# Places by a scan, an earlier shared product, and a new order on GpSimd in an attention and mixture-of-experts kernel

**Profiler page.** The page is one execution under the profiler, slowest core; times in us unless marked ns, Lnnn a source line. Parts: engine busy times, 40 slices in busy tenths (PEclk is TensorE's granted clock), DMA queues, the critical chain, the costliest instruction groups (busy, mean ns, idle before and its releaser), DMA issues.

```text
span 470.4 us, 9610 instructions
## 1 busy us (share of the span) xinstructions
PE 359.3 (76%) x2526; PEld 298.0 (63%) x2526; DVE 237.7 (51%) x941; ACT 237.6 (51%) x737; POOL 215.4 (46%) x281
## 2 busy tenths in 40 slices
PE   0666799987899579396446227999999999998991
PEld 0344457665667357274325216999998998898980
DVE  1323455766577275858245632554545444444540
ACT  1546677686377456042210005666666655556650
POOL 2422323244623762577641730554545454444552
PEclk9877889999599798779556556999999999999997
DMA  6992111222100110112110224233424242423110
GB/s 208 322 315 84 45 46 46 72 64 91 48 22 11 70 39 24 58 58 89 68 52 12 104 71 138 86 101 114 127 83 124 78 119 70 126 78 104 50 36 0
DMA packets 34792, 40.60 MB, mean 86 GB/s; under 512 B 5394, under 2 KB 29342, under 8 KB 34613
## 3 DMA queue, kind: packets, MB, share of 16 engines
q1 hardware_dynamic: 28756, 27.12, 19.5%
q0 software_dynamic: 5984, 12.87, 7.8%
HBM read 23.19 MB, written 18.53 MB: 89 GB/s over the span
## 4 chain that ended last, share of the span: by engine, by line
PE 34%; issue 21%; DVE 13%; POOL 8%; DMA 7%; SPq 7%; ACT 6%; another core or an unknown queue 1%; POOLq 1%; DVEq 0%; ACTq 0%
SPq L220 5%; POOL out L919 4%; DMA got<-scratch 3%; PE bank L290 3%; POOL scratch L867 3%; PE bank L302 3%; DMA out<-y_sb,got 3%; PE bank L374 3%; PE bank L326 2%; PE bank L384 2%; ACT normed L487 2%; PE bank L427 2%; PE bank L259 2%; PE bank L368 2%; PE bank L267 2%
## 5 line engine op out<-in xcount | busy, mean ns | idle before, releaser
L919 POOL DMA_INDIRECT out<-y_sb,got x91 | 88.3, 970 | 98.0 <-DVE y_sb L762 47.6
L867 POOL DMA_INDIRECT scratch<-rec,spot x64 | 63.6, 995 | 56.7 <-DVE hot L627 23.9
L831 DVE SCALAR_TENSOR_TENSOR hid<-bank,got,act 128x128 f32<-128x128 f32 x182 | 55.7, 347 | 66.5 <-PE bank L412 48.0
L563 ACT ACTIVATE act<-bank,got 128x128 f32<-128x128 f32 x182 | 56.9, 364 | 54.6 <-PE bank L408 36.0
L408 PE MATMUL bank<-w,gT 128*128 x364 | 60.5, 290 | 1.8 <-issue 1.3
L427 PE MATMUL bank<-w,hT 128*128 x364 | 57.0, 279 | 1.4 <-issue 0.6
L412 PE MATMUL bank<-w,gT 128*128 x364 | 56.3, 278 | 0.0
L408 PEld LDWEIGHTS bank<-w,gT 128*128 128x128 f32 x364 | 48.5, 194 | 5.6 <-issue 4.0
L427 PEld LDWEIGHTS bank<-w,hT 128*128 128x128 f32 x364 | 47.7, 191 | 3.3 <-issue 2.6
L412 PEld LDWEIGHTS bank<-w,gT 128*128 128x128 f32 x364 | 48.8, 195 | 0.0
L499 ACT ACTIVATE gT<-bank 128x128 f32<-128x128 f32 x91 | 25.2, 277 | 44.8 <-PE bank L402 43.2
(11 more groups left out here) (162 smaller groups left out, 637.5 us busy)
## 6 DMA issues: line engine op xcount, KB each, us to landing
got<-scratch SPq DMA_DIRECT2D x91, 132.0 KB
rec<-x SPq DMA_DIRECT2D x16, 256.0 KB, 3.6
ctx_in<-ctx_t SPq DMA_DIRECT2D x16, 256.0 KB, 2.8
scratch<-blank SPq DMA_DIRECT2D x1, 3696.0 KB, 13.2
w<-w_exp SPq DMA_DIRECT2D x1, 1536.0 KB, 9.3
out<-y_sb,got POOLq DMA_INDIRECT x91
scratch<-rec,spot POOLq DMA_INDIRECT x64
mask_sb<-mask SPq DMA_DIRECT2D x1, 512.0 KB, 5.9
```

Of the source, the lines that this page charges most:

```text
L563: ac.activation(act[i % 3][:, e, :], up_banks[i % 2][:, tile_at(e)], ACT.Silu, scale=got[i // 4 % SLOTS][:, i % 4, S_AT + e:S_AT + e + 1]) ...
L831: dve.scalar_tensor_tensor(hid[i % 3][:, e, :], gate_banks[i % 2][:, tile_at(e)], got[i // 4 % SLOTS][:, i % 4, Q_AT + e:Q_AT + e + 1], ac ...
L867: pool.indirect_dma_start(scratch, bass.IndirectOffsetOnAxis(spot[:, t:t + 1], 0), rec[:, t, :], None, bounds_check=PAIRS * REGION - 1, oo ...
L919: pool.indirect_dma_start(out, bass.IndirectOffsetOnAxis(got[q % SLOTS][:, i % 4, ID_AT:ID_AT + 1].bitcast(U32), 0), y_sb[q % SLOTS][:, i ...
```

**Timings so far.**

| | before |
|---|---|
| time, median of 3 runs | 475.02 us (471.82 to 476.99) |
| profiled execution, own time | 472.09 us |
| its span in the trace | 470.4 us |
| busy: PE, PE weight load | 359.3, 298.0 us |
| busy: VectorE, ScalarE, GpSimd | 237.7, 237.6, 215.4 us |
| granted TensorE clock, mean | 0.874 |

**Computes.**

```python
x = x + tanh(g_xattn) * xattn(layernorm(x), ctx, ctx, mask, Wq, bq, Wk, bk, Wv, bv)  # softmax attention, 64 keys
x = x + tanh(g_ffn) * ffn(layernorm(x), ...)

def ffn(x, gate_w, w1, w2, w3, sw1, sw2, sw3, expert_bias):
    scores = sigmoid(xf @ gate_w.T)                       # 8192 tokens x 8 experts
    _, sel = top_k(scores + expert_bias, 2)
    top_scores = take_along_axis(scores, sel, axis=1)
    # per chosen expert e:  r = x * top_score;  (silu(r @ w1[e].T) * (r @ w3[e].T)) @ w2[e].T * top_score
    shared = silu(xf @ sw1.T) * (xf @ sw3.T) @ sw2.T
    return shared + the two experts' results at each token
```

**Change tried.** Each batch's places now come from one scan and three products. The one-hot categories lie category by category (28 x n instead of n x 28); a scan along the tiles of each category, restarted by a pattern of ones and zeros, gives the sum up to and including each tile; ones times this sum minus the lower triangle (with its diagonal) times the one-hot gives the tokens ahead, and one product adds the running counts of the batches before. The batches become fewer and larger, and are placed early in their step on TensorE and VectorE. The shared network's last product moves from the end of a step to just behind the scores, and its addition on VectorE ahead of the hidden product. GpSimd issues two scatters between spreading and inverting, and up to three behind the inversion.

```diff
@@ -49,10 +49,11 @@
 STEPS = GROUPS + 8
 NORM_STEPS = GROUPS + 5
 
-ROUTES = [(0, 2, (8, 9, 10)), (2, 5, (11, 12, 13)), (5, 8, (14, 15, 16)), (8, 10, (16, 16, 17)), (10, 12, (18, 18, 19)),
-          (12, 14, (20, 20, 21)), (14, 15, (21, 21, 22)), (15, 16, (22, 22, 23))]
+ROUTES = [(0, 4, (10, 11, 12)), (4, 8, (14, 15, 16)), (8, 11, (17, 18, 19)), (11, 13, (19, 19, 20)), (13, 15, (21, 21, 22)),
+          (15, 16, (22, 22, 23))]
 ROUTE_OPS = 28
-ONE_HOT, ROUTED = 22, 28
+COUNTED, ROUTED = 23, 28
+SIZES = sorted({TILES * (hi - lo) for lo, hi, _ in ROUTES})
 MOST = TILES * max(hi - lo for lo, hi, _ in ROUTES)
@@ -60,11 +61,13 @@
 
     plan, ready = {}, []
     for s in range(STEPS):
+        early = ready[:2] if s < NORM_STEPS else []
+        ready = ready[len(early):]
         for b, (lo, hi, parts) in enumerate(ROUTES):
             if parts[2] == s:
                 ready += [(b, t) for t in range(TILES * lo, TILES * hi)]
-        n = 5 if s < GROUPS + 2 else len(ready)
-        plan[s], ready = ready[:n], ready[n:]
+        n = 3 if s < NORM_STEPS - 1 else len(ready)
+        plan[s], ready = (early, ready[:n]), ready[n:]
     return plan
@@ -113,8 +116,9 @@
         ident, ones = sb("ident", [P, P]), sb("ones", [P, P])
-        before, upto = sb("before", [P, P]), sb("upto", [P, P])
-        ones_r, before_r = sb("ones_r", [P, P], F32R), sb("before_r", [P, P], F32R)
+        minus, upto = sb("minus", [P, P]), sb("upto", [P, P])
+        ones_r, minus_r = sb("ones_r", [P, P], F32R), sb("minus_r", [P, P], F32R)
+        restart = {n: sb(f"restart{n}", [P, PAIRS * n]) for n in SIZES}
         own_half, gate_own = sb("own_half", [P, PAIR]), sb("gate_own", [P, PAIR])
@@ -140,9 +144,10 @@
         cat = sb("cat", [P, MOST])
-        cat_hot, taken = ring("cat_hot", 2, [MOST, PAIRS], F32R), sb("taken", [P, MOST, PAIRS])
+        cat_hot, so_far = ring("cat_hot", 2, [PAIRS * MOST], F32R), ring("so_far", 2, [PAIRS * MOST], F32R)
+        taken = sb("taken", [P, PAIRS * MOST])
         place = sb("place", [P, MOST])
-        part, running = sb("part", [P, PAIRS]), sb("running", [P, PAIRS], F32R)
+        running = sb("running", [P, PAIRS], F32R)
         spot = sb("spot", [P, ALL_TILES], U32)
@@ -330,18 +335,15 @@
             def find_places(b):
                 lo, hi, _ = ROUTES[b]
                 n = TILES * (hi - lo)
-                one_hot = cat_hot[b % 2]
-                at = side_bank[:, :n * PAIRS].rearrange("p (t c) -> p t c", t=n)
-                pe.wait_ge(route_made, ROUTE_OPS * b + ONE_HOT)
+                by_cat = lambda ap: ap[:, :n * PAIRS].rearrange("p (c t) -> p c t", t=n)
+                at = by_cat(side_bank)
+                pe.wait_ge(route_made, ROUTE_OPS * b + COUNTED)
                 if b == 0:
                     pe.wait_ge(split_made, 2)
-                done = pe.matmul(at, before_r[:, :], one_hot[:, :n, :], start=True, stop=False)
-                for t in range(n - 1):
-                    later = n - 1 - t
-                    done = pe.matmul(at[:, t + 1:, :], ones_r[:, :], one_hot[:, t:t + 1, :].to_broadcast([P, later, PAIRS]),
-                                     start=False, stop=(b == 0 and later == 1))
+                done = pe.matmul(at, minus_r[:, :], by_cat(cat_hot[b % 2]), start=True, stop=False)
+                done = pe.matmul(at, ones_r[:, :], by_cat(so_far[b % 2]), start=False, stop=(b == 0))
                 if b:
-                    done = pe.matmul(at, ones_r[:, :], running[:, :].unsqueeze(1).to_broadcast([P, n, PAIRS]), start=False, stop=True)
+                    done = pe.matmul(at, ones_r[:, :], running[:, :].unsqueeze(2).to_broadcast([P, PAIRS, n]), start=False, stop=True)
                 done.then_inc(pos_done, 1)
@@ -436,6 +438,9 @@
                     attend(s - 4)
+                for b, (_, _, parts) in enumerate(ROUTES):
+                    if parts[2] == s:
+                        find_places(b)
                 if 1 <= s <= GROUPS:
@@ -445,6 +450,8 @@
                     make_scores(s - 2)
+                if 7 <= s < GROUPS + 7:
+                    shared_down(s - 7)
                 if 6 <= s < GROUPS + 6:
@@ -452,11 +459,6 @@
                     shared_gate(s - 6)
-                if 7 <= s < GROUPS + 7:
-                    shared_down(s - 7)
-                for b, (_, _, parts) in enumerate(ROUTES):
-                    if parts[2] == s:
-                        find_places(b)
             count_all()
@@ -665,24 +667,29 @@
                                          rec[:, tiles, S_AT:S_AT + 2], ALU.mult, ALU.mult).then_inc(route_made, 1)
                 if b >= 2:
                     dve.wait_ge(pos_done, b - 1)
-                full = [P, n, PAIRS]
-                dve.tensor_tensor(cat_hot[b % 2][:, :n, :], cat_low.unsqueeze(1).to_broadcast(full),
-                                  cat[:, :n].unsqueeze(2).to_broadcast(full), ALU.is_equal).then_inc(route_made, 1)
+                full = [P, PAIRS, n]
+                by_cat = lambda ap: ap[:, :n * PAIRS].rearrange("p (c t) -> p c t", t=n)
+                dve.tensor_tensor(by_cat(cat_hot[b % 2]), cat_low.unsqueeze(2).to_broadcast(full),
+                                  cat[:, :n].unsqueeze(1).to_broadcast(full), ALU.is_equal).then_inc(route_made, 1)
+                dve.wait_ge(route_made, past + 22)
+                if b == 0:
+                    dve.wait_ge(restart_made, 2 * len(SIZES))
+                dve.tensor_tensor_scan(so_far[b % 2][:, :n * PAIRS], restart[n][:, :], cat_hot[b % 2].bitcast(F32)[:, :n * PAIRS], 0.0,
+                                       ALU.mult, ALU.add).then_inc(route_made, 1)
 
             def place_tokens(b):
                 lo, hi, _ = ROUTES[b]
                 n, past = TILES * (hi - lo), ROUTE_OPS * b
-                one_hot = cat_hot[b % 2][:, :n, :].bitcast(F32)
+                last = so_far[b % 2].bitcast(F32)[:, :n * PAIRS].rearrange("p (c t) -> p c t", t=n)[:, :, n - 1]
                 dve.wait_ge(pos_done, b + 1)
-                dve.tensor_tensor(taken[:, :n, :], one_hot, side_bank[:, :n * PAIRS].rearrange("p (t c) -> p t c", t=n),
+                dve.tensor_tensor(taken[:, :n * PAIRS], cat_hot[b % 2].bitcast(F32)[:, :n * PAIRS], side_bank[:, :n * PAIRS],
                                   ALU.mult).then_inc(route_made, 1)
-                dve.reduce_sum(part[:, :], one_hot.rearrange("p t c -> p c t"), X).then_inc(route_made, 1)
+                if b:
+                    dve.tensor_tensor(running[:, :], running[:, :].bitcast(F32), last, ALU.add).then_inc(route_made, 1)
+                else:
+                    dve.tensor_copy(running[:, :], last).then_inc(route_made, 1)
                 dve.wait_ge(route_made, past + 24)
-                dve.reduce_sum(place[:, :n], taken[:, :n, :], X).then_inc(route_made, 1)
-                if b:
-                    dve.tensor_tensor(running[:, :], running[:, :].bitcast(F32), part[:, :], ALU.add).then_inc(route_made, 1)
-                else:
-                    dve.tensor_copy(running[:, :], part[:, :]).then_inc(route_made, 1)
+                dve.reduce_sum(place[:, :n], taken[:, :n * PAIRS].rearrange("p (c t) -> p t c", t=n), X).then_inc(route_made, 1)
                 dve.wait_ge(route_made, past + 26)
@@ -784,13 +791,16 @@
                     norm_stats(s)
+                for b, (_, _, parts) in enumerate(ROUTES):
+                    if parts[2] == s:
+                        place_tokens(b)
                 if 2 <= s < GROUPS + 2:
...
                     dve.wait_ge(ones_made, 1)
-                    dve.wait_ge(tri_made, 2)
+                    dve.wait_ge(tri_made, 3)
                     dve.tensor_copy(ones_r[:, :], ones[:, :]).then_inc(split_made, 1)
-                    dve.tensor_copy(before_r[:, :], before[:, :]).then_inc(split_made, 1)
+                    dve.tensor_copy(minus_r[:, :], minus[:, :]).then_inc(split_made, 1)
                     dve.wait_ge(iota_made, 6)
@@ -803,17 +813,15 @@
                                              ALU.mult, ALU.add).then_inc(split_made, 1)
+                if 7 <= s < GROUPS + 7:
+                    shared_result(s - 7)
                 if 6 <= s < GROUPS + 6:
                     shared_hidden(s - 6)
-                if 7 <= s < GROUPS + 7:
-                    shared_result(s - 7)
                 for b, (_, _, parts) in enumerate(ROUTES):
...
                         weigh_pair(b)
-                    if parts[2] == s:
-                        place_tokens(b)
             count_tiles()
@@ -873,6 +881,7 @@
             pool.memset(ones[:, :], 1.0).then_inc(ones_made, 1)
+            pool.memset(minus[:, :], -1.0).then_inc(tri_made, 1)
             pool.memset(own_half[:, :], 1.0).then_inc(own_made, 1)
@@ -882,8 +891,9 @@
             pool.wait_ge(ones_made, 1)
-            pool.affine_select(out=before[:, :], in_=ones[:, :], compare_op=ALU.is_gt, fill=0.0, base=0, pattern=[[1, P]],
```

(17 more changed lines are left out.)

**Effect.** Faster: a run takes 3.7% less time than it did.

| | before | after |
|---|---|---|
| time, median of 10 runs each | 475.3 us | 457.95 us (451.98 to 463.87) |
| ratio after to before | | 0.9626, 95% interval 0.9563 to 0.9689 |
| profiled execution, own time; span | 472.09; 470.4 us | 456.16; 454.4 us |
| busy PE, VectorE, GpSimd | 359.3, 237.7, 215.4 us | 348.0, 231.3, 217.3 us |
| first gather begins (its row numbers are loaded) | 280.17 us | 262.56 us |

The ratio compares the means of those runs that lie within 1.5% of the fastest run of the same kernel, so it is not quite the quotient of the medians.

What follows compares the result with a forecast made beforehand. Only the 280 us until the first gather change, bound by chains of waits with no engine always full. The terms -20 -7 -8 -2 +4 sum to -33, taken as -27 us: 448 us, range 436 to 463.

Steps and rivals of the forecast that it cites:

- The shared product behind the scores: Before the first gather: its addition on VectorE, which holds the attention product for 8.9 us, gets hidden; 7 us gained.
- The held spreads: Routing steps before the first gather: early places and spreading ahead of the scatters remove about 20 us of TensorE's waits.
- The last inversion: GpSimd, end of the first part: five scatters ahead instead of eight, some 8 us sooner; the end behind it no longer.
- Fewer place products: Routing before the first gather: fewer products for the places give about 2 us.
- Start and larger batches: Eight pattern fills on GpSimd at the start, one scan per batch and larger batches on VectorE: some 4 us cost.
- The strongest way to the other side: GpSimd near 10 us every step, last inversion no sooner, twelve more scatters hold gathers 15 us: 482 us; slower 0.06.

**Why the direction was right and the terms were not.**

The forecast was 448 us (436 to 463); the kernel takes 457.95 instead of 475.3 us, a gain of 17 us where 27 were forecast. The time lies in the range, but not by the terms that were to bring it there: the two largest, 28 us together, came to nothing on balance, and two that were sized small made the gain. That the total still came within 10 us is in part luck.

What made the gain. Two parts of the change did: the shared network's last product moved behind the scores, and the scan with three products. The first alone on the kernel before took 462.53 us, ratio 0.9756 (0.9699 to 0.9814). Six batches instead of eight on top of it gave nothing (466.27 us). The scan with its three products on top of these brought 457.42 us, ratio 0.9645. The remaining parts, places early in the step and GpSimd's new order, left it there: with them the ratio is 0.9626. In the traces these two parts win 15 us up to GpSimd's last inversion (the last inverse standard deviations) and lose 15 us from there to the tables of the sorted tiles, for which the gathers wait.

Point by point:

- The shared product behind the scores, forecast at 7 us: right in its mechanism. TensorE no longer waits for VectorE's addition ahead of the attention product, and a plain step, one without places, takes 9.3 us instead of 10.0. Put back alone in the changed kernel it costs 1.3%, about 6 us (465.39 us). Done alone in the kernel before it gave 12 us; there two of TensorE's waits for GpSimd were shorter as well (3.55 and 3.79 us instead of 4.25 and 4.68).
- The held spreads, forecast at 20 us: this is the step that failed. TensorE waited for GpSimd's spread of the probabilities, held behind a batch's scatters; early places and spreading ahead of the scatters were to take these waits away. Four such places were counted, the trace before shows three (4.25, 4.68 and 7.40 us, each with a slow clock behind it). They did go, but not for nothing. With the place products at the front of the step TensorE, which runs its program in order, waits for VectorE's routing and scan instead: 3.54, 3.70 and 3.16 us. The three steps of the old waits got 23.8 us shorter, the three of the new ones 11.3 us longer. One of these took 17.6 us where it had taken 12.4; the granted clock was 0.66 in the 15 us from its start, and 0.50 from 120 to 128 us, against 1.00 on both sides, and the same two matmuls took 1.92 us there and 1.02 a step later. These are the two levels, 1.2 and 2.4 GHz. The Trainium skill (TensorE: Matmul & The Clock Gate, What's actually happening) says that the gate passes either half of the clock or all of it; the trace agrees with this pair of durations. With places at the end of the step again the kernel took 459.32 us, as much as with them at the front. With places in the middle, behind the scores, it took 450.04 us, ratio 0.9427: there the places of the three large batches wait for no scan, and no wait for the spread is above 0.91 us.
- The last inversion, forecast 8 us earlier since fewer scatters stand ahead of it: it came 7.7 us earlier, counted from the attention product of step 19. But the forecast that the end behind it stays "as long as now, not longer" was wrong. From the inversion to the tables the kernel before took 39.2 us and the changed one 47.3. The forecast had set the 36 us of the 28 scatters against the 40 us up to the gathers. Not their own sum made the end longer, but their unbroken run beside the routing: VectorE waited up to 5.22 us and ScalarE 3.22 us for products that had ended 2.9 to 4.9 us before they began. With these scatters held until the tables were written the stretch took 34.8 us. With GpSimd's old plan, 20 scatters behind the inversion instead of 28, it took 33.6 us and the whole kernel 453.91 us (ratio 0.9499), so here the new order gained nothing.
- Fewer place products, forecast at 2 us: too small; the scan with its three products gave 5.7 us by the traces, 2.1% (about 10 us) by the times.
- Start and larger batches, forecast as 4 us of cost: the first attention product starts at 37.57 us after and 37.59 before, so the fills show no cost. The six larger batches alone, without the scan, went with 466.27 instead of 462.53 us, which is not clear of the noise.

The strongest way to the other side, a GpSimd that is full and holds the gathers with twelve more scatters behind the inversion, did come in part, as the 8.1 us that this end grew, by another way than a full GpSimd.

**What to carry to other kernels.**

Work that one engine's program waits for should stand not as early as possible, but where its input is surely ready: here a wait at the front of an in-order program cost itself and the slower clock behind it. Before a removed wait is counted as gain, ask what the engine waits for next. A move that lets an engine's backlog pile up to the end is to be priced with what else runs beside that backlog.

**What the runs showed of the hardware.**

A long unbroken run of scatters from GpSimd (1.28 us from one to the next, 24 in a row) goes with late starts on other engines: VectorE's dependent operations, 0.2 us apart without scatters, came up to 1.4 us apart, even while waiting for VectorE's own results, and for some 3 us after the last scatter of the run. With the scatters held back these waits were gone. Shorter runs differ: with GpSimd's old plan in the changed kernel a run of 12 from 209 us on goes with waits of 2.68 us on VectorE and 4.16 on ScalarE near its end, for products that had ended 1.6 and 1.8 us before, while a run of 12 from 244 us on shows none. In the kernel before, the run of 16 behind the last inversion has two, of 0.70 and 1.12 us, on VectorE's own results. What delays them is open; it was not tried with the scatters spaced out.
